# Gated cross-attention with an expert layer on eight cores: folding maxima and row sums on VectorE instead of TensorE

## The chip, the cores and the metric

The kernel runs on the 8 cores of one Trainium2 chip as one program, each core on its own slice of the data, without any exchange between cores. The metric is the device time in microseconds of the slowest core, as the median of the runs. The inputs are drawn once; all arithmetic is in 32 bits, and products are made of split operands, as told below.

## The reference

The function is one block of a vision-language model: a cross-attention of text tokens on image features, and a linear layer with a small mixture of low-rank experts, each added through a tanh gate.

```python
# x: (4, 256, 512), ctx: (4, 1601, 512), 32 query heads of 128 in 8 groups, 8 key/value heads
q = (layernorm(x) @ Wq + bq).reshape(B, L, 8, 4, 128)
k, v = split(ctx @ Wkv + bkv)                     # (B, 1601, 8, 128) each
scores = einsum('blkgd,bmkd->bkglm', q, k) / sqrt(128)
o = einsum('bkglm,bmkd->blkgd', softmax(scores), v).reshape(B, L, 4096)
x = x + tanh(g_xattn) * (o @ Wo + bo)
xf = layernorm(x)
p = softmax(xf @ W_router.T); the two largest, made to sum to 1, zero elsewhere -> combine
h = einsum('nd,erd->ner', xf, A_stack) * combine[..., None]
out = x + tanh(g_ffn) * (xf @ W_base.T + b_base + 2 * einsum('ner,eor->no', h, B_stack))
```

The softmax subtracts each row's maximum over the 1601 keys and divides by each row's sum.

## The kernel before, in words

**Tiling.** Each core has 128 tokens of one batch element and all 1601 keys of it. The work goes through 8 groups `g` (one key/value head and its 4 query heads). Scores are held transposed: keys on the 128 partitions, the 4 x 128 = 512 pairs of head and token along the free axis. So the keys make 13 tiles `kt` (12 of 128 and one of 65), and all softmax rows of a group are 512 columns. For every group there are: `keys` (4 chunks of 402 keys, 48 matmuls), `query` (12 matmuls, four transposes), `scores` (13 tiles of 3 matmuls of 512 columns), `values` (the same number), `project` (4 heads, 12 matmuls). `value_tile` (12 matmuls of 256 columns) makes the values of two groups at once, 13 tiles for a pair. Each product of 32-bit numbers is three matmuls of rounded halves "hi" and "lo" (`product`, L1096 to L1098): a, b become a_hi, a_lo, b_hi, b_lo. So each operand is split first: ScalarE writes hi (`k_hi`, `v_hi`, `q_hi`, `p_hi`, `o_hi`), and VectorE or GpSimd lo as the difference (`k_lo`, `v_lo`, `q_lo`, `o_lo` on VectorE; `p_lo` and the weights' splits on GpSimd).

**The softmax of a group.** ScalarE copies each score tile from PSUM to `scoresT` (`evict`, L477). VectorE takes the elementwise maximum over the tiles (`running_max`, L762), which leaves for each partition and column the maximum over 13 keys. What remains is the maximum over the 128 partitions. Before, TensorE transposes the four 128x128 blocks (`max_transposes`), VectorE reduces along the free axis (`row_max`, L766), and TensorE spreads the result over all partitions by four transposes of a broadcast column (`max_spread`); both go through PSUM bank 3. Then come `subtract_max` (L774, 8 steps of one or two tiles), the exponential on ScalarE (L492), `p_hi` (L508), `p_lo` (L360) and `values`. The sums go the same way: `running_sum` (L790) over the tiles into PSUM, the last one into `column_sum`, then `row_sums` (four transposes on TensorE), `row_inverse` on VectorE (L796, L799), `inverse_spread` (four transposes), a copy on ScalarE (`inverse_rows`, L487) and `normalise` (L804).

**The order.** Each engine has one queue, written out by hand as a list of calls for an even and an odd group, and separate lists for the beginning and for groups 6 and 7. An engine works strictly in its list's order; the calls wait for semaphores of other engines. Work of two groups is interleaved: while the softmax of group g runs on the other engines, TensorE makes keys, query and scores of g + 1. Limits of the interleaving: scores have a ring of three PSUM banks, tile kt waits for running maximum kt - 3 (`scores`); `evict` of (g + 1, kt) waits for `p_lo` and `running_sum` of (g, kt), as they read the same slot of `scoresT`; `pT` has four slots up to group 5, for group 6 one slot for each tile, those from tile 8 on lie on the memory of ctx and wait for the last keys and value tiles (`p_hi`). SyncE's queue loads the next weights as soon as the last reader of the buffer is done.

**The beginning.** ctx arrives in four chunks and is split by ScalarE (`ctx_hi`) and VectorE (`ctx_lo`, L722); VectorE also makes the statistics of x (L828) and `gated_residual` (acc, L821). `keep_warm` gives TensorE idle transposes while it waits for data.

Of the kernel before, what the change touches and what calls it, by code (L numbers as in the profile page):

```python
# [22 lines left out]
ALU = mybir.AluOpType  # L23
# [36 lines left out]
B_XT, B_Q = 6, 6  # L60

# [10 lines left out]
def build(nc, x, ctxT, g_xattn, g_ffn, Wq, biases_d, Wk, Wv, Wo, bo, WbT_d, b_base, RAT_d,  # L72
# [61 lines left out]
    rmax = sb("running_max", [P, QW])  # L134
    mrow = sb("row_max", [P, GQ])
# [67 lines left out]
    mt_mm, mr_s, mb_mm = sem("max_transposed"), sem("row_max_ready"), sem("max_spread")  # L203
# [4 lines left out]
    rc_s, rsum_s = sem("inverse_rows_ready"), sem("row_sum_ready")  # L208
    o_add = sem("o_accumulated")
# [111 lines left out]
    def _(pool):  # L321
# [61 lines left out]
        split_wk(0)  # L383
        scaled_bias()
        split_wv(0)
        clear_score_tail()
        x_rstds()
        for i in range(0, 2):
            split_wq(1, i)
        split_wk(1)  # L390

        for g in range(KVH - 2):
            if g % 2 == 0:
                split_wo(g, 0)
                for kt in range(0, 2):
                    p_lo(g, kt)
                split_wo(g, 1)
                for kt in range(2, 13):
                    p_lo(g, kt)
                for i in range(0, 2):  # L400
                    split_wq(g + 2, i)
                split_wk(g + 2)
                split_wv(g // 2 + 1)
            else:
                for kt in range(0, 6):
                    p_lo(g, kt)
                split_wo(g, 0)
                for kt in range(6, 8):
                    p_lo(g, kt)
                split_wq(g + 2, 0)  # L410
                for kt in range(8, 13):
                    p_lo(g, kt)
                split_wo(g, 1)
                split_wq(g + 2, 1)
                split_wk(g + 2)

        g = KVH - 2
        for i in range(0, 2):
            split_wo(g, i)
        for kt in range(0, 13):  # L420
            p_lo(g, kt)
        split_wo(g + 1, 0)
        for kt in range(0, 13):
            p_lo(g + 1, kt)
        split_wo(g + 1, 1)

# [8 lines left out]
    def _(act):  # L435
# [48 lines left out]
        def inverse_rows(g):  # L484
            act.wait_ge(rb_mm, g + 1)
            need(act, on_s, g)
# [36 lines left out]
        for i in range(0, 4):  # L523
            ctx_hi(*CTX_UNITS[i])
        k_hi(0, 0)
        for i in range(4, 6):
            ctx_hi(*CTX_UNITS[i])
        x_hi()
        for i in range(0, 4):
            first_wq_hi(i)  # L530
        ctx_hi(*CTX_UNITS[6])
        k_hi(0, 1)
        for u in range(0, 2):
            v_hi(0, u)
        ctx_hi(*CTX_UNITS[7])
        q_copy(0)
        q_hi(0)
        tanh_gates()
        ctx_hi(*CTX_UNITS[8])
        k_hi(0, 2)  # L540
        evict(0, 0)
        ctx_hi(*CTX_UNITS[9])
        for kt in range(1, 4):
            evict(0, kt)
        k_hi(0, 3)
        for kt in range(4, 9):
            evict(0, kt)
        v_hi(0, 2)
        for kt in range(9, 13):
            evict(0, kt)  # L550
        v_hi(0, 3)

        for g in range(KVH - 2):
            if g % 2 == 0:
                q_copy(g + 1)
                k_hi(g + 1, 0)
                q_hi(g + 1)
                for b in range(0, 2):
                    exp(g, b)
                for kt in range(0, 2):  # L560
                    p_hi(g, kt)
                exp(g, 2)
                for c in range(1, 3):
                    k_hi(g + 1, c)
                for kt in range(2, 4):
                    p_hi(g, kt)
                exp(g, 3)
                for kt in range(0, 2):
                    evict(g + 1, kt)
                p_hi(g, 4)  # L570
                exp(g, 4)
                k_hi(g + 1, 3)
                p_hi(g, 5)
                for b in range(5, 7):
                    exp(g, b)
                v_hi((g + 1) // 2, 4)
                for kt in range(6, 10):
                    p_hi(g, kt)
                exp(g, 7)
                p_hi(g, 10)  # L580
# [920 lines left out]
```

## Time and profile before

| | |
|---|---|
| runs of the kernel before | 414.69, 412.81, 414.31 us |
| median | 414.31 us |
| span of the profiled execution, slowest core | 396.2 us |
| its own time | only the span is recorded; the median is 18.1 us above it |
| spans of the 8 cores | 391.6 to 396.2 us |
| TensorE busy | 380.0 us (96%) |
| VectorE busy | 287.3 us (73%) |
| GpSimd busy | 269.2 us (68%) |
| ScalarE busy | 227.7 us (57%) |

The span goes from the first to the last instruction of the slowest core. "Busy" of TensorE is modelled from pipelined matmuls, whose durations overlap: the distance from one start to the next says what an instruction costs, not its own duration. Times in rows are microseconds from the start of the span; brackets at the end of a row of the timeline hold the idle time of the engine before it, and what ended it.

### The profile page before, as it was taken

Reading aid. Unit: us, or ns where it says so; the run is one execution under the profiler, and the core shown is the slowest. Engines: PE = TensorE matmul, PEld = TensorE weight load, DVE = VectorE, ACT = ScalarE, POOL = GpSimd, SP = SyncE. Lnnn points to the kernel's source line nnn. Section 1 sums busy time; section 2 is a strip of 40 time slices with the busy share of each in tenths; the row PEclk is TensorE's granted clock in tenths of the full one; section 3 lists DMA queues with packets and bytes.
Section 4 is the critical chain, followed back from the end, with each engine's and each line's share of the span. In section 5 each row is a group of like instructions: output and inputs, shape, how many; then the busy total and the mean of one; then the engine's idle time right before and its main releaser. Section 6 shows DMA issues by size and latency. Waiting matters only on the chain.

```text
span 396.2 us, 7418 instructions; the slowest of 8 cores (391.6 to 396.2 us)
## 1 busy us (share of the span) xinstructions
PE 380.0 (96%) x2145; PEld 330.6 (83%) x2145; DVE 287.3 (73%) x427; ACT 227.7 (57%) x384; POOL 269.2 (68%) x206
## 2 busy tenths in 40 slices
PE   7898999999999999999999999999999999989985
PEld 7897889977998889878998889878998889867772
DVE  1578669975697559975797559974897489989553
ACT  3264448853686428853686429852786348959400
POOL 3405616978299947978299957978389959669910
PEclk9999899999999999999999999999999999999999
DMA  7952020012400060012300061013300020250000
GB/s 187 300 199 101 28 108 19 10 55 74 153 12 2 1 213 10 19 53 90 136 18 0 0 214 28 1 55 115 124 2 1 2 106 3 77 218 2 0 2 26
DMA packets 7719, 27.38 MB, mean 69 GB/s; under 512 B 1152, under 2 KB 3200, under 8 KB 5504
## 3 DMA queue, kind: packets, MB, share of 16 engines
q1 hardware_dynamic: 7680, 26.92, 20.4%
q8 instruction: 18, 0.29, 0.3%
q14 instruction: 21, 0.17, 0.1%
HBM read 26.65 MB, written 0.26 MB: 68 GB/s over the span
## 4 chain that ended last, share of the span: by engine, by line
PE 80%; DVE 7%; issue 5%; ACT 3%; DMA 2%; POOL 1%; SPq 1%; DVEq 0%; ACTq 0%; POOLq 0%
PE psum L1096 26%; PE psum L1097 25%; PE psum L1098 25%; PE psum L1145 4%; DMA x_in<-in_x 2%; DVE running_max L762 1%; DVE ctx_lo L722 1%; DVE acc L821 1%; ACT scoresT L477 1%; POOL pT_lo L360 1%; DVE oT_lo L808 1%; ACT ctx_hi L439 1%; ACT pT_hi L508 1%; DVE psum L804 1%; DVE psum L790 0%
## 5 line engine op out<-in xcount | busy, mean ns | idle before, releaser
L360 POOL TENSOR_TENSOR pT_lo<-scoresT,pT_hi 128x512 fp32r<-128x512 f32 (+1 forms) x104 | 132.4, 1300 | 61.0 <-ACT pT_hi L508 60.6
L477 ACT ACTIVATE scoresT<-psum 128x512 f32<-128x512 f32 (+1 forms) x104 | 59.2, 594 | 37.8 <-PE psum L1098 31.9
L762 DVE TENSOR_TENSOR running_max<-psum,running_max 128x512 f32<-128x512 f32 (+1 forms) x88 | 60.5, 688 | 18.0 <-ACT scoresT L477 14.0
L508 ACT ACTIVATE pT_hi<-scoresT 128x512 fp32r<-128x512 f32 (+1 forms) x104 | 62.9, 628 | 17.9 <-PE psum L1098 15.8
L774 DVE TENSOR_TENSOR scoresT<-scoresT,psum 128x1024 f32<-128x1024 f32 (+1 forms) x64 | 63.7, 1012 | 7.2 <-PE psum L1145 7.2
L492 ACT ACTIVATE scoresT<-scoresT 128x1024 f32<-128x1024 f32 (+1 forms) x64 | 57.1, 895 | 16.2 <-DVE scoresT L774 16.0
L790 DVE TENSOR_TENSOR psum<-psum,scoresT 128x512 f32<-128x512 f32 x88 | 61.0, 694 | 3.5
L1096 PE MATMUL psum<-wv_hi,ctx_lo 128*128 128x256 f32 (+1 forms) x208 | 58.2, 280 | 0.0
L1097 PE MATMUL psum<-wv_lo,ctx_hi 128*128 128x256 f32 (+1 forms) x208 | 58.0, 279 | 0.0
L1098 PE MATMUL psum<-wv_hi,ctx_hi 128*128 128x256 f32 (+1 forms) x208 | 58.0, 279 | 0.0
L1096 PE MATMUL psum<-ctx_hi,wk_lo 128*128 128x402 f32 (+1 forms) x128 | 46.3, 362 | 3.9 <-DVE ctx_lo L722 3.9
L1097 PE MATMUL psum<-ctx_lo,wk_hi 128*128 128x402 f32 (+1 forms) x128 | 44.5, 348 | 0.0
L1098 PE MATMUL psum<-ctx_hi,wk_hi 128*128 128x402 f32 (+1 forms) x128 | 44.5, 348 | 0.0
L1096 PE MATMUL psum<-q_hi,k_lo 128*128 128x512 f32 (+1 forms) x104 | 42.2, 406 | 1.2 <-DVE running_max L762 1.2
L1096 PE MATMUL psum<-pT_hi,v_lo 128*128 128x512 f32 (+1 forms) x104 | 41.7, 401 | 0.0
L1097 PE MATMUL psum<-q_lo,k_hi 128*128 128x512 f32 (+1 forms) x104 | 41.2, 397 | 0.0
L1098 PE MATMUL psum<-q_hi,k_hi 128*128 128x512 f32 (+1 forms) x104 | 41.0, 395 | 0.0
L1097 PE MATMUL psum<-pT_lo,v_hi 128*128 128x512 f32 (+1 forms) x104 | 40.8, 393 | 0.0
L1098 PE MATMUL psum<-pT_hi,v_hi 128*128 128x512 f32 (+1 forms) x104 | 40.8, 392 | 0.0
L1097 PEld LDWEIGHTS psum<-wv_lo,ctx_hi 128*128 128x128 f32 (+1 forms) x208 | 38.3, 184 | 1.7
L1096 PEld LDWEIGHTS psum<-wv_hi,ctx_lo 128*128 128x128 f32 (+1 forms) x208 | 38.2, 184 | 1.4
L1098 PEld LDWEIGHTS psum<-wv_hi,ctx_hi 128*128 128x128 f32 (+1 forms) x208 | 38.2, 184 | 0.0
(133 smaller groups left out, 716.0 us busy)
## 6 DMA issues: line engine op xcount, KB each, us to landing
wq_raw<-in_Wq SPq DMA_DIRECT2D x8, 1024.0 KB, 5.8
wo_raw<-in_Wo SPq DMA_DIRECT2D x7, 1024.0 KB, 5.9
wk_raw<-in_Wk SPq DMA_DIRECT2D x8, 256.0 KB, 2.6
wv_raw<-in_Wv SPq DMA_DIRECT2D x4, 512.0 KB, 3.7
ctx_raw<-in_ctxT SPq DMA_DIRECT2D x4, 402.0 KB, 11.0
last_wo_raw<-in_Wo SPq DMA_DIRECT2D x1, 1024.0 KB, 6.1
WbT<-in_WbT SPq DMA_DIRECT2D x1, 1024.0 KB, 8.5
ctx_raw<-in_ctxT SPq DMA_DIRECT2D x4, 201.0 KB, 5.3
```

The source lines that it names most:

```text
L360: pool.tensor_tensor(lo[0:n, :], sT[0:n, kt, :], f32(hi[0:n, :]), ALU.subtract)\
L439: act.activation(ctx[0][:, ks, valid], ctx_raw[:, ks, valid], ACT.Copy).then_inc(c_hi, 1)
L477: act.activation(sT[0:n, kt, :], bank(kt % S_RING)[0:n, :], ACT.Copy).then_inc(s_ev, 1)
L492: act.activation(part, part, ACT.Exp).then_inc(ex_s, 1)
L508: act.activation(p_slot(g, kt)[0][0:n, :], sT[0:n, kt, :], ACT.Copy).then_inc(p_hi_s, 1)
L762: dve.tensor_tensor(rmax[0:n, :], bank(kt % S_RING)[0:n, :], so_far, ALU.max).then_inc(mx_s, 1)
L774: dve.tensor_tensor(part, part, bank(B_M)[0:n, :].unsqueeze(1) .to_broadcast([n, len(STEPS[b]), QW]), ALU.subtract).then_inc(sub_s, 1)
L790: dve.tensor_tensor(sum_bank(g) if kt < KT - 1 else csum[:, :], sum_bank(g), sT[:, kt, :], ALU.add)\
L1096: nc.tensor.matmul(o, a[1], b[0], start=first, stop=False)
L1097: nc.tensor.matmul(o, a[0], b[1], start=False, stop=False)
L1098: ins = nc.tensor.matmul(o, a[0], b[0], start=False, stop=last)
L1145: ins = nc.tensor.transpose(o, source, ident[:, :])
```

## The change

The folds over the 128 partitions move from TensorE to VectorE, for the maxima of all 8 groups and the sums of groups 0 to 6. VectorE's `transpose` of a 128x512 tile transposes each 32x32 block in place of the whole. The steps: `max_flip` (block transposes of the running maximum: SBUF to SBUF), `max_quadrant` (reduction over the 32 columns of each block: 128x512 to 128x16, to PSUM), `max_halves` (partitions 0 to 63 and 64 to 127 are swapped by two small copies and combined), `max_quarters` (the same for neighbouring 32 partitions, by four small copies), and `max_spread` (a block transposes of the 128x16 row, each element repeated 32 times, which lays the maximum of each column on all partitions, to PSUM bank 3). Each step waits for the one before by a semaphore on VectorE itself. The sums take the same path with `add`, and a `reciprocal` of the 128x16 row before the spread, which goes to `inverse_rows` in SBUF; the copy on ScalarE falls away. Group 7's sums keep TensorE's way.

```diff
+        def max_flip(g):
+            dve.wait_ge(mx_s, (KT - 1) * (g + 1))
+            fold_step(dve.transpose(flip[:, :], rmax[:, :]))
+
+        def quadrant(o, op):
+            folded()
+            fold_step(dve.tensor_reduce(o[:, 0:NB], flip[:, :].rearrange("p (b j) -> p b j", j=BLK), AX.X, op))
+
+        def halves(o, op):
+            quad, two = o[:, 0:NB], o[:, NB:2 * NB]
+            folded()
+            dve.tensor_copy(swap[0:64, :], quad[64:128, :])
+            fold_step(dve.tensor_copy(swap[64:128, :], quad[0:64, :]))
+            folded()
+            fold_step(dve.tensor_tensor(two, quad, swap[:, :], op))
+
+        def quarters(o, op):
+            two = o[:, NB:2 * NB]
+            folded()
+            for at, of in ((0, 32), (32, 0), (64, 96)):
+                dve.tensor_copy(swap[at:at + 32, :], two[of:of + 32, :])
+            fold_step(dve.tensor_copy(swap[96:128, :], two[64:96, :]))
+            folded()
+            fold_step(dve.tensor_tensor(full[:, :], two, swap[:, :], op))
+
+        def max_spread(g):
+            folded()
+            dve.transpose(bank(B_M).rearrange("p (b j) -> p b j", j=BLK),
+                          full[:, :].unsqueeze(2).to_broadcast([P, NB, BLK])).then_inc(mb_s, 1)
...
+        def inverse(g):
+            folded()
+            fold_step(dve.reciprocal(full[:, :], full[:, :]))
+
+        def inverse_spread(g):
+            folded()
+            dve.transpose(rrow[:, :].rearrange("p (b j) -> p b j", j=BLK),
+                          full[:, :].unsqueeze(2).to_broadcast([P, NB, BLK])).then_inc(inv_s, 1)
```

All lists of calls are written anew. On TensorE, the loop now takes an odd group and the even one behind it at once. Its order (the sets of transposes are gone from it):

```diff
+                keys(g + 1, 0)
+                query(g + 1)
+                keys(g + 1, 1)
+                query_transposes(g + 1)
...
+                scores(g + 1, 12)
+                for c in range(0, 2):
+                    keys(g + 2, c)
+                query(g + 2)
+                keys(g + 2, 2)
+                query_transposes(g + 2)
                 for h in range(0, 4):
                     project(g, h)
+                keys(g + 2, 3)
+                scores(g + 2, 0)
+                values(g + 1, 0)
...
+                scores(g + 2, 12)
+                for kt in range(4, 6):
+                    value_tile((g + 1) // 2 + 1, kt)
+                project(g + 1, 0)
+                value_tile((g + 1) // 2 + 1, 6)
+                for h in range(1, 4):
+                    project(g + 1, h)
+                value_tile((g + 1) // 2 + 1, 7)
```

In the last stage TensorE makes all scores of group 7 with the value tiles 8 to 12 between them, then all `values` of group 6, then all of group 7, then `row_sums(7)` and `project(6)`; before, values of 6 and the transposes for group 7's maximum stood among them, and row sums ahead of the last values tile. GpSimd splits both halves of `last_wo` behind the last `p_lo`; before, one half stood ahead of it.

In the beginning VectorE's order changes so:

```diff
-        for i in range(0, 2):
-            ctx_lo(*CTX_UNITS[i])
+        for i in range(0, 3):
+            ctx_lo(0, i)
         x_stats()
-        ctx_lo(*CTX_UNITS[2])
         x_mean_var()
-        ctx_lo(*CTX_UNITS[3])
+        ctx_lo(0, 3)
         x_var_eps()
         k_lo(0, 0)
-        ctx_lo(*CTX_UNITS[4])
         x_normalised()
...
+        k_lo(0, 1)
+        v_lo(0, 0)
+        for i in range(0, 2):
+            ctx_lo(2, i)
         q_bias(0)
-        k_lo(0, 1)
         q_lo(0)
+        gated_residual()
+        for i in range(0, 2):
+            ctx_lo(3, i)
+        for kt in range(1, 5):
+            running_max(0, kt)
         k_lo(0, 2)
-        ctx_lo(*CTX_UNITS[8])
-        gated_residual()
-        ctx_lo(*CTX_UNITS[9])
```

TensorE there has scores 4 and 5 and a value tile ahead of the last key chunk, where it had four score tiles ahead of it. GpSimd splits half of Wq[1], then Wk[1], then the other half.

## Rows read from the trace of the kernel before

**Rows 1.** The page, part 1: busy time, share of the span, instructions.

```profile
PE 380.0 (96%) x2145; PEld 330.6 (83%) x2145; DVE 287.3 (73%) x427; ACT 227.7 (57%) x384; POOL 269.2 (68%) x206
```

**Rows 2.** Spans and granted clock of the cores, the slowest and the fastest.

```profile
core 1: 396.2 us, clock 0.994
...
core 4: 391.6 us, clock 1.000
```

**Rows 3.** Stretches of the slowest core: busy time (instructions), granted clock, DMA share, GB/s.

```profile
57.50:100.00 42.50, 42.02 (x232) 36.33 (x231) 32.69 (x48) 26.78 (x45) 32.02 (x23) 1.00 0.17 61
...
188.80:235.00 46.20, 46.16 (x269) 40.94 (x268) 33.24 (x49) 27.42 (x46) 32.90 (x24) 1.00 0.19 61
235.00:277.30 42.30, 41.87 (x232) 36.58 (x231) 32.61 (x48) 26.75 (x45) 34.73 (x25) 1.00 0.18 60
...
321.00:360.00 39.00, 37.11 (x210) 31.90 (x209) 36.90 (x54) 29.80 (x52) 30.53 (x23) 1.00 0.22 78
```

**Rows 4.** TensorE's waits: line, releaser, us in total, times, longest.

```profile
PE psum L1096 <- DVE ctx_lo L722: 3.9, 3, 2.4
```

**Rows 5.** Timeline of TensorE around eight transposes: start, duration, line, operation.

```profile
188.67 0.60 PE L1145 MATMUL psum<-ident,q_nat 128*128 128x128 f32 x4
189.10 0.60 PE L1145 MATMUL psum<-ident,row_max 128*128 128x128 f32 x4
...
189.73 0.34 PE L1097 MATMUL psum<-ctx_lo,wk_hi 128*128 128x402 f32 x1
...
189.91 0.34 PE L1098 MATMUL psum<-ctx_hi,wk_hi 128*128 128x402 f32 x1
```

**Rows 6.** TensorE's timeline behind its longest stall, and the stretch 39 to 42.

```profile
40.13 0.67 PE L1096 MATMUL psum<-ctx_hi,wk_lo 128*128 128x396 f32 x1 [2.40 <-DVE ctx_lo L722]
...
40.92 0.53 PE L1098 MATMUL psum<-ctx_hi,wk_hi 128*128 128x396 f32 x1
41.25 0.53 PE L1096 MATMUL psum<-ctx_hi,wk_lo 128*128 128x396 f32 x1
...
39.00:42.00 3.00, 1.87 (x6) 1.91 (x7) 2.79 (x4) 0.00 (x0) 2.85 (x2) 0.66 0.02 5
```

**Rows 7.** Timelines of VectorE and GpSimd in the beginning.

```profile
35.36 2.89 DVE L821 SCALAR_TENSOR_TENSOR acc<-bo_rows,tanh_gates,x_in 128x512 f32<-128x512 f32 x1
...
34.75 2.94 POOL L339 TENSOR_TENSOR wq_lo<-wq_raw,wq_hi 128x1024 fp32r<-128x1024 f32 x1
```

**Rows 8.** VectorE's timeline: independent, dependent and small operations.

```profile
148.81 0.68 DVE L743 TENSOR_TENSOR q_lo<-psum,q_hi 128x512 fp32r<-128x512 f32 x1
149.41 0.68 DVE L774 TENSOR_TENSOR scoresT<-scoresT,psum 128x512 f32<-128x512 f32 x1
...
164.37 3.90 DVE L790 TENSOR_TENSOR psum<-psum,scoresT 128x512 f32<-128x512 f32 x5
...
171.39 0.18 DVE L799 RECIPROCAL row_inverse<-row_sum 128x4 f32<-128x4 f32 x1
171.49 0.69 DVE L750 TENSOR_TENSOR v_lo<-psum,v_hi 128x512 fp32r<-128x512 f32 x1
...
388.80 0.16 DVE L1072 RECIPROCAL f_small<-f_small 128x1 f32<-128x1 f32 x1
389.07 0.16 DVE L1073 TENSOR_TENSOR f_small<-f_small 128x1 f32<-128x1 f32 x1
...
390.40 0.29 DVE L1082 TENSOR_TENSOR f_hidden<-psum,f_small 128x128 f32<-128x128 f32 x1
```

**Rows 9.** Timelines around the last stage: TensorE, VectorE, GpSimd.

```profile
317.24 0.40 PE L1097 MATMUL psum<-q_lo,k_hi 128*66 128x512 f32 x1
...
317.47 0.39 PE L1098 MATMUL psum<-q_hi,k_hi 128*66 128x512 f32 x1
...
370.48 0.69 DVE L790 TENSOR_TENSOR column_sum<-psum,scoresT 128x512 f32<-128x512 f32 x1 [0.17 <-DVE psum L790]
...
356.18 16.63 POOL L360 TENSOR_TENSOR pT_lo<-scoresT,pT_hi 128x512 fp32r<-128x512 f32 x13 [3.42 <-ACT pT_hi L508]
```

More of the change, by code:

```diff
@@ L555, in _ @@
                 q_copy(g + 1)
[L556 to L558 removed]
+                for b in range(0, 3):
                     exp(g, b)
@@ new lines, in _ @@
+        max_quadrant(0)
+        max_halves(0)
+        k_lo(1, 0)
+        max_quarters(0)
+        max_spread(0)
+        for b in range(0, 3):
+            subtract_max(0, b)
+        k_lo(1, 1)
+        q_bias(1)
+        running_sum(0, 0)
+        q_lo(1)
+        running_sum(0, 1)
+        subtract_max(0, 3)
+        k_lo(1, 2)
+        running_sum(0, 2)
+        subtract_max(0, 4)
+        running_max(1, 1)
+        subtract_max(0, 5)
+        running_sum(0, 3)
+        k_lo(1, 3)
+        running_max(1, 2)
@@ L918, in _ @@
[L918 to L937 removed]
+                accumulate(g - 1)
@@ new lines, in _ @@
+                running_max(g + 1, 10)
+                inverse_spread(g)
+                normalise(g)
+                running_max(g + 1, 11)
+                o_lo(g)
+                running_max(g + 1, 12)
+                max_flip(g + 1)
+                max_quadrant(g + 1)
+                max_halves(g + 1)
+                max_quarters(g + 1)
+                v_lo((g + 1) // 2, 2)
+                max_spread(g + 1)
+                for b in range(0, 2):
+                    subtract_max(g + 1, b)
@@ L1362, in _ @@
+                project(g + 1, 0)
[3 more added lines that the diff above has]
+                value_tile((g + 1) // 2 + 1, 7)
+            else:
+                pass
         g = KVH - 2
+        keys(g + 1, 0)
         query(g + 1)
-        max_transposes(g)
+        keys(g + 1, 1)
         query_transposes(g + 1)
-        max_spread(g)
-        for c in range(0, 2):
+        for c in range(2, 4):
             keys(g + 1, c)
-        scores(g + 1, 0)
@@ L1382, in _ @@
-        values(g, 0)
-        for kt in range(8, 10):
-            scores(g + 1, kt)
-        row_sums(g)
-        for kt in range(10, 13):
-            scores(g + 1, kt)
-        for kt in range(1, 3):
-            values(g, kt)
-        max_transposes(g + 1)
-        max_spread(g + 1)
-        for kt in range(3, 10):
-            values(g, kt)
-        inverse_spread(g)
-        for kt in range(10, 13):
-            values(g, kt)
-        for kt in range(0, 6):
-            values(g + 1, kt)
```

819 lines of the change are left out of this document (411 added, 408 removed).

## The prediction

> **What bounds the kernel now.** I read the page's busy shares first: TensorE 96% busy, VectorE 73% [rows 1]. Then the cores [rows 2]: spans from 391.6 to 396.2 us, and the spread is all in the beginning, because from the first row maximum on every core takes the same time. Then the stretches from one row maximum to the next [rows 3]: 42.3 and 46.2 us for a pair of groups, TensorE busy to within 0.4 us of either, VectorE 33.24 and 32.61, so 65.9 us of 88.5. Only in the last stage (321 to 360) is VectorE nearly full too, 36.9 of 39.0. TensorE's largest wait for another engine's result is 3.9 us on ctx_lo, all of it in the beginning [rows 4]. So in the loop TensorE's instruction stream is the bound; in the last stage TensorE, VectorE and GpSimd are level; in the beginning a stall decides which core is slowest.
>
> **What one set of transposes costs on TensorE.** A modelled duration of 0.60 us says too little; the pitch counts. Eight transposes start at 188.67, the second matmul behind them at 189.73, where the pitch is 0.18 (189.73 to 189.91) [rows 5]. So eight cost 1.06 - 0.18 = 0.88 us, a set of four 0.44; I take 0.45 for a set alone, whose start is dearer. The change removes max_transposes and max_spread of 8 groups (16 sets) and row_sums and inverse_spread of 7 (14 sets). Up to the last score tile of group 6 that is 12 + 12 = 24 sets, **-10.8 us**. With them go TensorE's waits in the loop, together 1.8 us (stretch less busy time in [rows 3], over all six stretches from 57.5 to 321, of which three stand there): **-1.8 us**. Sets behind that point belong to the last stage, below.
>
> **What a fold costs on VectorE.** Independent 128x512 operations start 0.60 us apart (148.81, 149.41); five dependent ones take 3.90, so 0.80 apart; small independent ones start 0.10 apart (171.39, 171.49), dependent ones 0.27 (388.80, 389.07) [rows 8]. A maximum fold is flip, reduction, two copies, one combination, four copies, one combination, spread: 0.8 + 0.8 + 0.65 + 0.85 + 0.6 to 0.8 = 3.7 us. A sum fold has running maxima between its steps and a reciprocal more: 3.2 us. The block transposes don't stand in the trace. From below: 0.60 us, an ordinary 128x512 pass. From above: 1.2 us, a block array that fills and drains in turn, twice the streaming time of a 128x512 pass (dearer still is a rival). I take 0.60 to 0.70, because flip and spread are single passes over the same 128x512 elements, nearest to those rows. Whether a small operation with a PSUM operand is dearer isn't shown either; 128x128 with a PSUM source took 0.29 [rows 8], on the line of the others, so nothing to +0.1 us each.
>
> The Trainium skill, page "VectorE: DVE Perf Modes", section "The three transpose paths", gives 311 ns for a 128x128 bf16 block transpose on VectorE. Beside the 0.29 us of an ordinary 128x128 operation [rows 8] that reads as one element a cycle; the estimate from that page for 128x512 is 0.7 to 0.75 us, and the total would move by under 1 us.
>
> **The loop.** A pair of groups gets four folds (13.8 us) and loses two row_max and two row_inverse (3.0): 65.9 + 10.8 = 76.7 us of VectorE against 88.5 - 3.6 = 84.9 of TensorE. It fits on the mean, but not evenly. From the last scores of an odd group to those of the next, TensorE now has, at pitches of 0.23 us for 512 columns (317.24 to 317.47 [rows 9]), 0.18 for 402 and half of 0.23 for 256, keys 8.8 (48 matmuls), query 2.8 (12), query transposes 0.45, project 2.8, scores 9.0, values 9.0 (39 each) and four value tiles 5.5 (48): 38.3 us. VectorE has there two folds, 12 maxima, 13 sums, 8 subtractions, four k_lo, two v_lo, two oT_lo, normalise, accumulate and q, with the waits of dependent ones: 39 us. The ring of three score banks lets VectorE lag; score tile 12 needs maximum 9, which I find about 1.7 us early. In the other halves (45.2 against 38.5) it catches up. The max fold's chain has cover: from the last scores to values(g, 0) TensorE has 15 to 21 us of keys, query and project, the chain (eviction, maximum, fold, subtraction, exponential, pT_hi, pT_lo) takes 13 to 14. oT has to be ready 3.5 us after the last values and takes 3.1. Behind a late VectorE instruction stands everything on its queue, above all k_lo and q_lo, which TensorE's next scores need. I put **+2.5 us** for stalls of this kind (0 to 6).
> GpSimd's own load (wq, wo, wk, wv splits and 26 pT_lo, about 70 us a pair) stays under 85. ScalarE loses seven inverse_rows, which costs and gives nothing, as it isn't full.
>
> **The beginning.** On the slowest core acc (gated_residual), with both tensors in SBUF, starts at 35.36 and ends 2.89 us later, just behind GpSimd's wq_lo (34.75 to 37.69) [rows 7]; ctx_lo behind it is late, TensorE waits 2.40 us (start to start 2.75) and then runs some nine matmuls at a granted clock of 0.66 in the mean, so partly at 1.2 GHz, with a pitch of 0.33 in place of 0.18 [rows 6]. In the new order acc stands at about 30 us, before Wq[1] has landed and GpSimd is at work, and scores 4 and 5 with a value tile stand ahead of the last key chunk, so ctx_lo has some 3 us to spare. That gives back 2.6 + 1.3. ctx_lo(0, 2) no longer stands behind the statistics of x, and xn comes before the ctx_lo of chunk 1: about 1.2 us. Sum 5.1; as ctx_lo can still meet GpSimd's wq split I take **-4.7 us** (-1 to -6). A core that isn't caught (391.6) gains only 1 to 2 there, but the slowest core is what is timed.
>
> **The last stage.** From the last score tile of group 6 (317.47 + 0.23) to the end of column_sum of group 7 (370.48 + 0.69) are 53.5 us [rows 9]. Now value tiles 4 to 7 (5.5) and project(5) (2.8) stand behind that score tile and no longer ahead of it: **-8.3 us** ahead, and they come back here. VectorE then has: first maximum step and lag 2.3, fold of 6, subtractions, sums and k_lo, v_lo, q to the last maximum of group 7: 37.9 (pT_hi of tiles 8 to 12 waits for the last value tile, 31 us in, as their slots lie on ctx); fold of 7 3.8; subtractions, sums, the fold of the sums of 6 and normalise 19.2. Sum 63.2, against 53.5: **+9.7 us**, of it 8.3 moved work. TensorE alone would need 58. GpSimd's thirteen pT_lo (16.63 us [rows 9]) end level with it. The order at the end (row sums behind the last values, last_wo split behind pT_lo) gives **+0.4**.
>
> **The sum.** -10.8 - 1.8 + 2.5 - 4.7 - 8.3 + 9.7 + 0.4 = -13.0 us: a span of 396.2 - 13.0 = 383 us. Of the profiled execution only the span is known; the runs' median is 414.3, 18.1 us above it (launch and end, which the change doesn't touch, and the difference of executions), and I keep that distance: **401 us**.
>
> **The rivals.**
> - Slow block transposes, 1.2 us each: four more times 0.55 in each of the three short halves, where VectorE has no room (about +1.6 each after the slack), six in the last stage (+3.3): 401 + 8 = 409. For it: a transposed block needs all its rows first. Against: streaming passes of any kind take 0.60.
> - The orders don't fit: a chain in VectorE's queue is late in each group, and the 12.6 us of the loop are eaten by waits; what stays is the beginning, 410. For it: VectorE at 90% of a pair and above 100% in the short half. Against: each dependency I followed had 0.3 to 2 us to spare.
> - The flip waits for GpSimd, as acc did [rows 7]: nine flips in full places times some 0.5 us, less slack, 404. The Trainium skill, page "SBUF — State Buffer", section "Who interferes with whom", says that a VectorE instruction with at most one SBUF input outside the two-port modes doesn't contend with GpSimd, and that one with two does. By that rule this rival falls, and the rows of acc agree with its second half; no row here shows its first.
> - Slower than before: block transposes so dear that VectorE bounds every half. Each 0.1 us more costs 3 x 0.4 + 0.6 = 1.8 us past the slack of 5, so it decides from about 1.7 us a transpose; at 2.4 us (four streaming times) the short halves take 46, the last stage 73: 433 us. For it: nothing in the trace bounds them. Against: the same as above.
>
> **How the numbers follow.** My forecast with its own spread (397 to 405) 0.63, slow transposes 0.14, unfitting orders 0.12, the waiting flip 0.06, slower 0.05. The range takes the forecast and most of the first three: 396 to 409. This kernel can tell about 0.5% (2 us) from no change: faster 0.94, same 0.01, slower 0.05.
>
> **What would show it.** A 128x512 TRANSPOSE group at about 0.69 us; pitch of 0.27 in the folds; a pair of groups at 85 to 86 us; TensorE's waits on VectorE lines in the loop under 1 us a group; no 2.9 us acc and a last score tile of group 0 before 49; VectorE without idle time from there to the end in the last stage. Wrong would be: TRANSPOSE above 1 us, stretches that stay at 88, or a stall on ctx_lo as before.

## The result, and the profile after

| | kernel before | kernel after |
|---|---|---|
| median of the runs, us | 413.56 (412.62 to 414.69) | 386.25 (386.15 to 388.30) |
| ratio | | 0.933 [0.928, 0.938] |
| span of the profiled execution, slowest core, us | 396.2 | 384.6 |
| a timed run less its own slowest core's span, us | 1.5 to 1.6 (13 runs, below) | 1.6 |

The change makes the kernel 27.3 us faster; I had forecast 13 (401 us, range 396 to 409). The span came out as summed, 384.6 for 383. What failed is the step from the span to the time. As shown below, the kernel before is usually timed with a lowered TensorE clock on its slowest core and the kernel after is not; its few runs without one, among 32 on two chips, took 397.5, 398.0 and 399.0 us, so at full clock the change is worth 11 to 13 us.

The page, part 1, of the kernel after, to be held against [rows 1]:

```profile
PE 370.1 (96%) x2025; PEld 318.4 (83%) x2025; DVE 322.0 (84%) x577; ACT 221.9 (58%) x377; POOL 267.5 (70%) x206
```

TensorE has lost 120 matmuls, the 30 sets of four, and VectorE has gained 150 instructions and 34.7 us. TensorE is still 96% busy: the bound stayed where it was, with less to do.

The spans and granted clock of two cores of after, beside [rows 2] (the spans of all eight lie between these two): the spread has shrunk from 4.6 to 1.0 us.

```profile
core 3: 384.6 us, clock 0.996
...
core 6: 383.6 us, clock 0.996
```

The new groups on VectorE's list of instruction groups (line, engine, operation, out<-in, count | busy us, mean ns of one | idle before):

```profile
L794 DVE TENSOR_REDUCE psum<-block_transposed 128x16 f32<-128x512 f32 x15 | 10.3, 684 | 0.5
...
L824 DVE STREAM_TRANSPOSE psum<-row_of_four 128x512 f32<-128x512 f32 x8 | 5.8, 720 | 0.2
...
L842 DVE STREAM_TRANSPOSE inverse_rows<-row_of_four 128x512 f32<-128x512 f32 x7 | 4.9, 703 | 0.0
```

A block transpose of 128x512 takes 0.70 to 0.72 us, beside 0.68 to 0.69 for ordinary passes of that size [rows 8], with PSUM or SBUF as its output, and the small operations in PSUM 0.17 to 0.18, as the next fence shows. The flips stand in a fence further below.

One fold of a maximum on VectorE's timeline (start, duration), with a k_lo set between its steps:

```profile
49.12 0.71 DVE L786 STREAM_TRANSPOSE block_transposed<-running_max 128x512 f32<-128x512 f32 x1
49.93 0.69 DVE L794 TENSOR_REDUCE psum<-block_transposed 128x16 f32<-128x512 f32 x1
50.73 0.18 DVE L799 COPY swapped_row<-psum 64x16 f32<-64x16 f32 x1
50.92 0.17 DVE L800 COPY swapped_row<-psum 64x16 f32<-64x16 f32 x1
51.19 0.18 DVE L802 TENSOR_TENSOR psum<-psum,swapped_row 128x16 f32<-128x16 f32 x1
51.41 0.64 DVE L741 SCALAR_TENSOR_TENSOR k_lo<-psum,biases,k_hi 128x402 fp32r<-128x402 f32 x1
...
52.91 0.17 DVE L811 TENSOR_TENSOR row_of_four<-psum,swapped_row 128x16 f32<-128x16 f32 x1
53.19 0.73 DVE L824 STREAM_TRANSPOSE psum<-row_of_four 128x512 f32<-128x512 f32 x1
54.02 2.42 DVE L850 TENSOR_TENSOR scoresT<-scoresT,psum 128x512 f32<-128x512 f32 x3
```

Read the starts, not the durations: 0.8 us from transpose to reduction to first copy, 0.27 from the second copy to the combination that depends on it (50.92 to 51.19), 0.28 from the last combination to the spread (52.91 to 53.19). The fold takes 4.9 us from 49.12 to 54.02 with the k_lo in it.

To split the 11.6 us of span by place, I use the last score matmul of a group (its stationary side is 66 columns wide, so its rows are easy to find). TensorE's timeline of before, for groups 0, 1, 3 and 5; group 6 is in [rows 9], at 317.47:

```profile
51.63 0.40 PE L1098 MATMUL psum<-q_hi,k_hi 128*66 128x512 f32 x1
...
93.52 0.39 PE L1098 MATMUL psum<-q_hi,k_hi 128*66 128x512 f32 x1
...
182.32 0.39 PE L1098 MATMUL psum<-q_hi,k_hi 128*66 128x512 f32 x1
...
270.76 0.39 PE L1098 MATMUL psum<-q_hi,k_hi 128*66 128x512 f32 x1
```

and of after, for groups 0, 1, 3, 5 and 6:

```profile
46.97 0.40 PE L1219 MATMUL psum<-q_hi,k_hi 128*66 128x512 f32 x1
...
84.56 0.40 PE L1219 MATMUL psum<-q_hi,k_hi 128*66 128x512 f32 x1
...
170.00 0.40 PE L1219 MATMUL psum<-q_hi,k_hi 128*66 128x512 f32 x1
...
255.10 0.40 PE L1219 MATMUL psum<-q_hi,k_hi 128*66 128x512 f32 x1
...
293.73 0.40 PE L1219 MATMUL psum<-q_hi,k_hi 128*66 128x512 f32 x1
```

Group 0: 4.7 us earlier. Groups 1 to 3: 85.4 us for 88.8; groups 3 to 5: 85.1 for 88.4. Group 6: 23.7 us earlier. The stretches of after between these points show what bounds a pair: TensorE is busy throughout, and VectorE has 37.0 of 39.2 and 39.4 of 46.2 us (columns as in [rows 3]).

```profile
84.80:124.00 39.20, 38.65 (x203) 33.56 (x202) 37.05 (x68) 25.65 (x43) 35.02 (x26) 1.00 0.19 61
124.00:170.20 46.20, 46.17 (x263) 40.76 (x263) 39.42 (x72) 26.75 (x46) 32.22 (x24) 1.00 0.19 63
```

The last stage gives part of it back. The stretch from group 6's last score matmul to the end of column_sum, VectorE's timeline from the fold of group 7 to column_sum, and GpSimd's:

```profile
293.96:359.44 65.48, 60.35 (x302) 47.36 (x300) 60.32 (x107) 41.45 (x69) 49.36 (x36) 0.97 0.21 61
...
333.55 1.48 DVE L773 TENSOR_TENSOR running_max<-psum,running_max 128x512 f32<-128x512 f32 x2
335.14 0.71 DVE L786 STREAM_TRANSPOSE block_transposed<-running_max 128x512 f32<-128x512 f32 x1
...
339.43 2.42 DVE L850 TENSOR_TENSOR scoresT<-scoresT,psum 128x512 f32<-128x512 f32 x3
...
358.75 0.69 DVE L864 TENSOR_TENSOR column_sum<-psum,scoresT 128x512 f32<-128x512 f32 x1
...
342.11 16.26 POOL L366 TENSOR_TENSOR pT_lo<-scoresT,pT_hi 128x512 fp32r<-128x512 f32 x13 [8.91 <-ACT pT_hi L521]
```

column_sum ends 65.5 us after group 6's last score matmul (before 53.5). For the values of group 7, TensorE waits for GpSimd's pT_lo ten times, 4.0 us together: GpSimd sat idle for 8.9 us until the chain maximum, fold, subtraction, exponential, pT_hi reached it.

**What the timed runs show.** Each timed run has its cores' spans and mean granted clock. The two cores of a pair (0 and 1, 2 and 3, ...) show the same clock to within a few thousandths. On chip 4 (chips go by the numbers of the record, which gives none for the first result), the kernel before was timed 13 times and the unchanged kernel after 4 times (387.5 for 413.9 us). 28 of the 52 pairs of before stood at a mean clock of 0.91 to 0.93 with spans of 411.4 to 414.4 us, two more at 0.82 with 438, and 22 at 0.99 to 1.00 with 392 to 397. I call the 30 "low pairs". A run takes its slowest core, each of the 13 had such a pair, and each took 1.5 to 1.6 us more than its slowest span: 413.98 for 412.4, 415.91 for 414.4. The kernel before was also timed without a low pair, in one of 12 further runs on chip 4 (398.0 us) and two of seven on chip 15 (397.5 and 399.0). The profiled execution of before had none either [rows 2]; it was such an exception. For the runs of the first result only times are on record for before, no clocks; that they had low pairs is inferred from their 412.6 to 414.7 us. Of after, 1 pair of 16 was low (402.1 us), and none in the four runs of the first result.

### The profile page after: what moved, and what is told of

Read it like the earlier page. It is cut to its first block, busy times and chain, and to the rows that moved or that the text cites. A ratio compares the mean times of both kernels' runs of the same rounds, so it can differ in the third digit from the quotient of the medians.

```text
span 384.6 us, 7347 instructions; the slowest of 8 cores (383.6 to 384.6 us)
## 1 busy us (share of the span) xinstructions
PE 370.1 (96%) x2025; PEld 318.4 (83%) x2025; DVE 322.0 (84%) x577; ACT 221.9 (58%) x377; POOL 267.5 (70%) x206
## 4 chain that ended last, share of the span: by engine, by line
PE 65%; DVE 17%; issue 10%; ACT 3%; DMA 2%; POOL 1%; SPq 1%; DVEq 1%; ACTq 0%; POOLq 0%
PE psum L1217 21%; PE psum L1218 21%; PE psum L1219 21%; DVE scoresT L850 4%; DVE running_max L773 2%; DMA x_in<-in_x 2%; DVE psum L864 2%; PE psum L1266 1%; ACT pT_hi L521 1%; DVE v_lo L761 1%; ACT scoresT L505 1%; POOL pT_lo L366 1%; DVE swapped_row L808 1%; DVE psum L794 1%; DVE ctx_lo L733 1%
## 5 line engine op out<-in xcount | busy, mean ns | idle before, releaser
L490 ACT ACTIVATE scoresT<-psum 128x512 f32<-128x512 f32 (+1 forms) x104 | 61.1, 595 | 44.4 <-PE psum L1219 38.1
L505 ACT ACTIVATE scoresT<-scoresT 128x1024 f32<-128x1024 f32 (+1 forms) x64 | 55.9, 895 | 17.7 <-DVE scoresT L850 17.7
L850 DVE TENSOR_TENSOR scoresT<-scoresT,psum 128x1024 f32<-128x1024 f32 (+1 forms) x64 | 62.9, 1013 | 0.8
L521 ACT ACTIVATE pT_hi<-scoresT 128x512 fp32r<-128x512 f32 (+1 forms) x104 | 61.2, 623 | 2.3 <-PE psum L1219 2.0
L1217 PE MATMUL psum<-ctx_hi,wk_lo 128*128 128x402 f32 (+1 forms) x128 | 44.9, 351 | 1.2 <-DVE ctx_lo L733 1.2
```

The lines of the kernel that those rows point to most:

```text
L490: act.activation(sT[0:n, kt, :], bank(kt % S_RING)[0:n, :], ACT.Copy).then_inc(s_ev, 1)
L505: act.activation(part, part, ACT.Exp).then_inc(ex_s, 1)
L521: act.activation(p_slot(g, kt)[0][0:n, :], sT[0:n, kt, :], ACT.Copy).then_inc(p_hi_s, 1)
L850: dve.tensor_tensor(part, part, bank(B_M)[0:n, :].unsqueeze(1) .to_broadcast([n, len(STEPS[b]), QW]), ALU.subtract).then_inc(sub_s, 1)
L1217: nc.tensor.matmul(o, a[1], b[0], start=first, stop=False)
```

## The experiments

**What the edits of the span are worth.** Transposes put back on TensorE as dummies (28 sets of four), the folds alone, the orders alone. First the kernel after unchanged, as a reference on that chip.

> The changed kernel, unchanged, beside the kernel before on one chip, with the granted clock of all cores in each run. In the last pair of runs before's slower cores had stretches of 15 us with a granted clock of 0.81 (three or four of them in a core, mean clock 0.97) and took 400 us, where cores without them took 392 to 396. Theory 1 (clock): the changed kernel has fewer or none of these stretches (mean clock over 0.99 on every core), 386 us, so its gain here is the 12 us of my sum plus what the stretches cost before. Theory 2 (chip): the stretches belong to the chip and hit both kernels alike; then it takes 391 to 394.

387.5 us for 413.9, ratio 0.935 [0.927, 0.944]: as in the first result. The time is theory 1's, but before's stretches of low clock on this chip are not the short ones of the expectation; how long they are is shown further below.

> The changed kernel with four dummy transposes of the identity ahead of score tiles 0, 3, 6 and 9 of groups 1 to 7 (28 sets of four, written to the bank that the scores then overwrite). By the price of 0.45 us a set the span grows by 12.6 us, less what falls into waits of TensorE (in the last stage, where VectorE is late): 8 to 12.6. If the transposes are what brought the stretches of lower clock, they come back here and the time grows by 15 to 20.

```
             m = keys_in(kt) + keys_in(kt) % 2
+            if g >= 1 and kt in (0, 3, 6, 9):
+                for _ in range(4):
+                    nc.tensor.transpose(bank(kt % S_RING, P), ident[:, :], ident[:, :])
             product(bank(kt % S_RING)[0:m, :], [a[:, kt * P:kt * P + m] for a in kh],
```

395.9 us (387.5 unchanged): 28 sets cost 8.4 us, 0.30 each, within the 8 to 12.6 expected. Up to the last score matmul of group 6, where TensorE's stream is the bound, 24 sets cost 8.5 us (302.57 for 293.73, less 0.37 that this execution was already late in group 0), 0.35 each:

```profile
302.57 0.40 PE L1219 MATMUL psum<-q_hi,k_hi 128*66 128x512 f32 x1
```

Taking transposes off TensorE pays in the span, though a fifth less than the 0.45 I had read from [rows 5]. The two pairs of groups measured above say 0.40 (3.3 to 3.4 us less for 8 sets, of which 0.1 to 0.2 are waits), if all of the rest is put down to the sets. The low clock did not come back with the transposes: 1 pair of 16 was low (a run of 414.0 us).

> The folds alone: the lists of before, each row_max replaced by the whole fold on VectorE at its place, row_inverse of groups 0 to 6 too, the transposes on TensorE and inverse_rows gone. If the new order is only needed to keep the loop at TensorE's pace, this loses at each group's start: the fold stands in one piece ahead of k_lo and q_lo; I expect the span 3 to 8 us under before's. If folds alone carry the gain: 12 us under. If VectorE in a bad order bounds: no gain.

```
         def row_max(g):
-            dve.wait_ge(mt_mm, g + 1)
...
+            max_flip(g)
+            max_quadrant(g)
+            max_halves(g)
+            max_quarters(g)
+            max_spread(g)
...
                 query(g + 1)
-                max_transposes(g)
                 keys(g + 1, 0)
                 query_transposes(g + 1)
-                max_spread(g)
```

422.9 us, slower than before, where I expected 3 to 8 us less. 12 of 20 pairs are low; the other cores have spans of 408 to 412 us, some 15 more than before's 392 to 397. Their mean clock is 0.97 to 0.98, as it falls to 0.5 behind the longest waits (0.50 from 368 to 373 us on core 3, behind one of 6.8 us), so part of the 15 us is clock that the waits cost. TensorE's waits of its slowest core:

```profile
PE psum L1184 <- POOL pT_lo L366: 8.1, 4, 6.8
PE psum L1184 <- DVE v_lo L758: 5.7, 3, 2.8
```

> The orders alone: the lists of the changed kernel with the folds back on TensorE and their sets of transposes put into TensorE's list where their operands are ready. By my sum TensorE gets back 30 sets (13.5 us) and VectorE's last stage gets lighter; the beginning's gain stays: span 390 to 394, 4 us under before. If it is the order that avoids the stretches of lower clock, the mean clock is over 0.99 on all cores; if it is the absence of transposes, it is 0.97 on one die as before.

```
                 o_lo(g - 1)
-                max_quadrant(g)
-                max_halves(g)
-                max_quarters(g)
+                row_max(g)
...
             if g % 2 == 0:
+                max_transposes(g)
                 keys(g + 1, 0)
+                max_spread(g)
                 query(g + 1)
```

(The edit also puts values of group 6 and row sums back among the last stage's matmuls on TensorE, so there the order is not wholly the new one.) 414.8 us, ratio 1.002 [0.998, 1.006], where I expected spans of 390 to 394. Of its 40 pairs 1 is low; the other cores have 408.9 to 415.3 us, one of them 410.1 at a mean clock of 0.999. So the ratio of 1 is a coincidence: it sets before at the low clock against a kernel that is 13 us or more slower at full clock. By my reading of the lists, the new orders put v_lo late to make room for folds that are missing here; that TensorE waits for v_lo is shown:

```profile
PE psum L1126 <- DVE v_lo L766: 11.6, 6, 2.3
```

So neither half, in the one placement of each that was tried, gives anything in the span: without low pairs each is some 13 us or more slower than before, and the 7 us of loop and last stage came only with both together. My rival "the orders don't fit" is what happens to the folds in the old lists.

**Where the other 16 us come from.** The first pair of runs asked for the beginning on chip 1, where the clock behaved in another way.

> The kernel before, unchanged, to see the span of each core in each run. My sum of the changed kernel's span came out (383.2 against 384.6 us measured), the time did not (401 against 386.25), because the 18 us between the profiled span of before (396.2) and its runs (412.6 to 414.7) were kept as something outside the span. Theory A: they are inside the span: before's ordinary execution is some 411 us long on its slowest core, and the profiled one of 396.2 was an exceptional one; then the spans of this run lie at 410 to 413 on at least one core with a lower granted clock, and time less span is under 3 us. Theory B: they lie outside (launch): spans near 396, times near 413.

402.6 us. Each run took 1.5 to 1.6 us more than its own slowest span, so the distance lies inside the span, as theory A has it, and not in the launch (theory B). The 411 us of theory A did not show on this chip.

> Before with only two moves on VectorE in the beginning: ctx_lo(0, 2) ahead of the statistics of x, and gated_residual ahead of k_lo(0, 2) and the last two ctx_lo. If the beginning is worth what I put (4.7 us on the slowest core), the slowest core's first row maximum moves from 55.3 to about 51 and the time falls by 3 to 5 us. If whatever makes before's runs 18 us longer than its profiled span starts with the stall in the beginning (theory C), this run falls by far more, to about 396 to 400. If the lists of the loop are what matters, it falls by 5 us at most.

```
-        for i in range(0, 2):
+        for i in range(0, 3):
             ctx_lo(*CTX_UNITS[i])
         x_stats()
-        ctx_lo(*CTX_UNITS[2])
...
         q_lo(0)
+        gated_residual()
         k_lo(0, 2)
         ctx_lo(*CTX_UNITS[8])
-        gated_residual()
```

402.6 unchanged, 401.4 with the edit. Both are mixtures: on that chip the cores of one die lost clock in several short stretches (means of mostly 0.96 to 0.98), in both kernels alike, and those spans set the time (slowest cores 399 to 404). The pairs of the other die, near full clock, have 392.2 to 395.3 us with the edit (median of ten 394.5) and 393.3 to 399.2 without (median of 22 396.2): 1.7 us less, not the 3 to 5 I expected of the time. In the profiled executions the latest first row maximum of the eight cores starts at 52.1 us for 57.2, so the stall of a late core is gone. On the time the run says little, and nothing on theory C, as no pair stood at 0.93 here with or without the edit. That also shows that the stretch below isn't the same on every chip.

Then, on chip 4, where before loses its clock, the whole beginning exchanged between the kernels:

> The kernel before with the whole beginning of the kernel after (the lists of VectorE, ScalarE and GpSimd up to the first group), the loop and the folds as before. Theory: the order of the beginning decides whether a pair of cores falls to a granted clock of 0.81 right after the first burst of TensorE; then such pairs become rare (before: 30 of 52 pairs on one chip), and the time is that of the undisturbed cores less what the beginning saves, 391 to 396. Rival: the loop or the folds decide it; then about half of the pairs still fall to 0.81 and the time stays at 408 to 413.

```
-        for i in range(0, 2):
-            ctx_lo(*CTX_UNITS[i])
+        for i in range(0, 3):
+            ctx_lo(0, i)
         x_stats()
-        ctx_lo(*CTX_UNITS[2])
...
-            ctx_hi(*CTX_UNITS[i])
+            ctx_hi(0, i)
+        ctx_hi(1, 0)
```

The edit takes over more than the three lists that the expectation names: TensorE's order of group 0, its value tiles and scores, comes with them. 394.6 us for 413.9, ratio 0.952 [0.946, 0.959]; 1 low pair of 20 (and one at 0.957, in the same run of 419.8 us), where before had 28 of 48 in the same comparison. In the profiled execution all cores are at 0.999 to 1.000, the slowest at 392.1 us.

> The kernel after with the whole beginning of the kernel before, the loop, the folds and the end as after. Theory: low-clock pairs come back in about half of the pairs, the slowest core at 401 to 405 (16 to 18 us over the undisturbed cores, which stand at 386 to 390). Rival: it is the loop's; then the time is 386 to 390 with no pair at 0.81.

The same edit turned round, in the kernel after: 405.5 us, 10 low pairs of 24, at 403 to 404 us, the others at 386 to 392. One core of either kind:

```profile
core 1: 403.3 us, clock 0.926
core 2: 385.6 us, clock 0.996
```

The exchange works both ways, so the beginning carries 18 to 19 us, some 3 to 4 of them span, and neither the loop's orders nor the folds do. The other runs on chip 4 agree: with the old beginning 80 of 144 pairs were low (before 30 of 52 and 28 of 48, b_fold 12 of 20, a_oldbegin 10 of 24), with the new one 4 of 92 (a_same 1 of 16, a_tr 1 of 16, a_pefold 1 of 40, b_newbegin 1 of 20), with and without transposes on TensorE. What in the beginning? TensorE has two idle gaps there in the old order: 0.2 to 1.9 us ahead of the third part of group 0's keys (it waits for ctx_lo), and 0.5 us ahead of the transposes of x (it waits for xn). Each was filled with dummy matmuls in the kernel before:

> The kernel before with five more dummy matmuls ahead of the transposes of x, which fill TensorE's wait of about 0.5 us there. If that gap right ahead of the burst is what leads to the low clock, low-clock pairs become rare and the time is 394 to 399; if not, it stays at 408 to 414 (on a chip where the kernel before stands there).

```
         for kt in range(0, 2):
             value_tile(0, kt)
+        keep_warm(5)
         x_transposes()
```

413.9 us for 413.9; 31 low pairs of 48. The second gap alone is not it. Spans and clock of its cores:

```profile
core 1: 411.5 us, clock 0.928
core 2: 396.3 us, clock 0.995
core 3: 394.9 us, clock 1.000
core 4: 411.9 us, clock 0.928
```

This run is the best look at the low clock. Stretches of core 4 (stretch, length, busy us of TensorE, its loads, VectorE, ScalarE, GpSimd, then granted clock, DMA share, GB/s):

```profile
12.00:20.50 8.50, 7.76 (x64) 7.32 (x63) 6.16 (x9) 2.13 (x3) 4.22 (x5) 1.00 0.97 297
20.50:100.00 79.50, 77.77 (x393) 69.94 (x393) 56.35 (x78) 44.73 (x76) 41.54 (x29) 0.81 0.20 65
100.00:179.00 79.00, 79.00 (x397) 71.55 (x396) 52.94 (x77) 43.41 (x71) 51.70 (x37) 0.81 0.17 61
179.00:250.00 71.00, 70.55 (x397) 61.28 (x397) 48.48 (x73) 39.96 (x69) 51.98 (x37) 1.00 0.18 57
```

and the same of core 3, at full clock:

```profile
20.50:100.00 79.50, 77.29 (x441) 68.17 (x440) 58.75 (x83) 46.00 (x79) 45.24 (x31) 1.00 0.25 83
100.00:179.00 79.00, 78.17 (x446) 68.98 (x445) 62.25 (x92) 51.67 (x87) 60.71 (x44) 1.00 0.15 49
```

The clock falls to 0.81 at 20.5 us, just as the keys of group 1 begin, stays there for about 159 us while the load is the same as afterwards, and comes back. "PE busy" can't show it, since the slower matmuls fill the time: 77.77 and 77.29. The count shows it: 790 recorded matmuls for 887. So does the pitch; the query's matmuls on core 4,

```profile
28.12 0.43 PE L1096 MATMUL psum<-wq_hi,xT_lo 128*128 128x512 f32 x1
28.38 0.43 PE L1097 MATMUL psum<-wq_lo,xT_hi 128*128 128x512 f32 x1
```

and on core 3,

```profile
28.06 0.39 PE L1097 MATMUL psum<-wq_lo,xT_hi 128*128 128x512 f32 x1
28.29 0.39 PE L1098 MATMUL psum<-wq_hi,xT_hi 128*128 128x512 f32 x1
```

start 0.26 us apart for 0.23. Of 159 us some 17 are lost (11% fewer matmuls), which is the difference of the two spans.

> The kernel before with 14 more dummy matmuls (58 for 44) ahead of the keys of group 0, which fill TensorE's wait of 1 to 1.6 us before that group's third part. If that idle time some 5 us ahead of the burst is what leads to the low clock, low-clock pairs become rare and the time is 394 to 399; if not, 408 to 414.

```
         keys_part(0, 0, 1)
-        keep_warm(44)
+        keep_warm(58)
         keys_part(0, 0, 2)
```

397.8 us for 413.9, ratio 0.961 [0.956, 0.965]; 1 low pair of 20, the others at 392.1 to 396.9 us, which are before's own spans at full clock. TensorE's waits of the slowest core in the stretch from 12 to 24 us are down to the one for xn (two of the other cores keep 0.4 us for ctx_lo):

```profile
PE psum L1145 <- DVE xn L840: 0.5, 1, 0.5
```

One constant changed takes 16 us, and 397.8 is what the kernel before costs when its clock holds: its profiled span, 396.2, and 1.6 us.

Three runs more, on chip 15 (before there 413.3; 7 low pairs of 28), asked how far the gap explains it:

> The kernel before with VectorE's beginning alone from the kernel after (the third and fourth quarter of the context's first rows split ahead of the statistics of x and the residual); ScalarE and GpSimd as before. The whole new beginning took the low clock away (1 of 20 pairs of cores for 28 of 48). If VectorE's order does it, low-clock pairs are rare here too and the time is 392 to 397; rival: it needs ScalarE's order, then half the pairs stay at 0.93 mean clock and the time is 408 to 414.

```
         q_lo(0)
-        k_lo(0, 2)
-        ctx_lo(*CTX_UNITS[8])
         gated_residual()
-        ctx_lo(*CTX_UNITS[9])
-        for kt in range(1, 4):
+        for i in range(0, 2):
+            ctx_lo(3, i)
+        for kt in range(1, 5):
             running_max(0, kt)
+        k_lo(0, 2)
```

397.6 us, no low pair of 16, with VectorE's order of the beginning alone. It takes the xn gap away and leaves the ctx_lo gap, at up to 1.8 us on single cores. On before's odds here (7 of 28, in five of its seven runs) 4 low pairs would have been expected, so four runs without one are a sign and no proof. b_newbegin is the firmer case: all its profiled cores wait 0.5 to 1.4 us for ctx_lo at that place, and none is low. So the ctx_lo gap by itself doesn't bring the low clock about, just as filling the xn gap doesn't take it away.

> The kernel after with 14 dummy matmuls fewer (30 for 44) ahead of the third part of the keys of group 0: TensorE's wait there grows from about 1 us to about 2.5 us, and nothing else changes. If a longer wait there is enough to bring the low clock back, pairs at a mean clock of 0.92 to 0.93 return and the time is 401 to 404; if the wait alone does not decide, it stays at 386 to 388.

```
-        keep_warm(44)
+        keep_warm(30)
```

396.4 us: two runs of 388.8 and 390.2, two of 402.6 and 403.2 with a low pair each, 2 of 16. The gap is now 1.8 to 3.8 us long; the pairs that aren't low have spans of 383.4 to 388.6 us. The kernel after unchanged had 1 low pair of 32 on other occasions and wasn't timed on this chip, so 2 of 16 doesn't show that the longer gap brings the low clock back, and it does show that such a gap seldom does. Neither expectation (401 to 404 or 386 to 388) holds as a whole.

> The kernel after with 14 more dummy matmuls (58 for 44) there: it fills the wait of about 1 us. The last low-clock pairs (1 of 16) should go; the time is 385 to 387, no faster than the kernel after, since the wait is only filled. If the dummy matmuls run past the data, up to 1 us slower.

387.2 us (386.7 to 387.5), no low pair of 16. The edit fills the gap on six of the eight profiled cores (0.3 and 1.1 us are left on the others). That costs or gains nothing, within 0.3% of the unchanged kernel; it may spare it the rare low pair, which 16 pairs can't show.

## Why the prediction was right in the span and wrong in the time

The terms, against the rows:

| step | forecast, us | measured, us |
|---|---|---|
| beginning, slowest core | -4.7 | -4.7 (51.63 to 46.97) |
| 24 sets of transposes, 0.45 each | -10.8 | -9.7 (0.40 each) |
| TensorE's waits in the loop gone | -1.8 | -1.8 |
| new stalls in the loop | +2.5 | +1.0 |
| value tiles and project moved behind | -8.3 | -8.5 (what remains of the sum below) |
| all of it up to group 6's last score | -23.1 | -23.7 |
| last stage | +9.7 | +12.0 |
| order at the end | +0.4 | +0.1 |
| span | -13.0 | -11.6 |
| distance of the time from the span, after | 18.1, as before | 1.6 |

- **Transposes on VectorE.** 0.70 to 0.72 us, a step above the 0.60 to 0.70 I took and where the estimate from the Trainium skill, page "VectorE: DVE Perf Modes", section "The three transpose paths", stood (0.7 to 0.75). The rivals of 1.2 us and of 1.7 us and more fall.
- **GpSimd and the flip.** All eight flips take 711 to 715 ns, also while GpSimd reads two tensors in SBUF, as at 127.40. The row of acc is the other side: out of GpSimd's way at 30.57 it takes 0.74 us, for 2.89 in [rows 7]. Both agree with the rule I cited from the page "SBUF — State Buffer", section "Who interferes with whom", of the Trainium skill: one SBUF input doesn't contend, two do.

```profile
L786 DVE STREAM_TRANSPOSE block_transposed<-running_max x8: 711/711/715, 49.1 to 335.1; 128x512 f32<-128x512 f32 x8
...
127.20 2.40 POOL L345 TENSOR_TENSOR wq_lo<-wq_raw,wq_hi 128x1024 fp32r<-128x1024 f32 x1
...
127.40 0.71 DVE L786 STREAM_TRANSPOSE block_transposed<-running_max 128x512 f32<-128x512 f32 x1
...
30.57 0.74 DVE L897 SCALAR_TENSOR_TENSOR acc<-bo_rows,tanh_gates,x_in 128x512 f32<-128x512 f32 x1
```

- **The loop.** A pair of groups at 85.1 to 85.4 us was forecast at 85 to 86. A set was worth 0.40, not 0.45, and the stalls 1.0 us, not 2.5 (the stretches between the last score matmuls less TensorE's busy time: 1.8 us before, 1.0 after). Two small misses that cancel. The split of the 23.7 us among the terms is good to about 1 us: at the 0.35 us a set of the dummies (a_tr) the sets are worth 8.4, and the last line of the five, which is only what remains, 9.8.
- **The last stage** was mis-sized by 2.3 us, in three terms: the last maximum of group 7 ends 41.1 us behind the point, for 40.2; its fold takes 4.4 us from end of maximum to first subtraction (335.03 to 339.43), for 3.8; and the rest 20.0 for 19.2. I had VectorE without idle time there; it has 60.3 of 65.5 us busy, and GpSimd's thirteen pT_lo, which I had level with VectorE, are what TensorE waits for. That the span came out at 384.6 for 383.2 is partly luck: the sets (1.1 us too dear) and the last stage (2.3 us too cheap) erred one way, the stalls (1.5 us too many) and two smaller terms the other.
- **The failed step** is the one that reads "the runs' median is 414.3, 18.1 us above it (launch and end, which the change doesn't touch, and the difference of executions), and I keep that distance". The sentence names the difference of executions and then keeps it for a changed kernel, without a row to say why it should stay. The part for launch and end is 1.6 us. The other 16.5 were a state of the clock which, on chip 4, before has in over half of its core pairs and so in nearly every run, and which after has almost never. It hangs on the beginning (b_newbegin, a_oldbegin). The clue was in the data: a span and a median 4.6% apart with no low clock in the profile are a sign that the profiled execution wasn't like those timed, and that the change was to be priced for a kernel at two clocks. With 1.6 us for the ends, the same sum gives 385 us.

**What stays open** is why the new beginning keeps the clock up. Two different edits of before do so (58 dummies ahead of the third keys part; VectorE's new order, though with four runs only), a third (filling 0.5 us ahead of x's transposes) doesn't, and a longer gap in after had 2 low pairs of 16. Among the cores of one run, those with the low clock have no longer gaps than the others: in b_warm_x, between 12 and 24 us, core 0 (low) didn't wait for ctx_lo at all, core 4 (low) 0.7 us and core 3 (full) 1.7. Core 4's line, then core 3's:

```profile
PE psum L1096 <- DVE ctx_lo L722: 0.7, 1, 0.7
...
PE psum L1096 <- DVE ctx_lo L722: 1.7, 1, 1.7
```

So filling the ctx_lo gap of before shifts the odds (28 of 48 to 1 of 20), but no gap length decides for a core. What the parts of ScalarE, GpSimd and TensorE in the new beginning would do alone wasn't tried.

## What to carry to other kernels

Before adding a kernel's timed distance to a profiled span, ask what is in it: hold a timed run against the slowest core's span of that same execution (here 1.6 us apart), and if the median stands much further from the profiled span than that, look for a clock state that a timed run has and the profile hasn't; a change in the beginning may then be worth more than all of its instructions. Moving a cross-partition fold from TensorE to VectorE paid here only with the lists rebuilt around it: each half alone lost some 13 us or more even without low pairs, both together won 7. And in a stretch where TensorE looks 98% busy in both, count its matmuls or read their pitch, as busy time hides a lower clock.

## What the runs showed of the hardware that I had not expected

- The granted clock has a level of 0.81 beside 1.0 and 0.5 (0.50 from 40 to 41 us in the profile of before, behind the stall of [rows 6]). In before it begins with the first dense keys of group 1 and lasts about 159 us (20.5 to 179 on core 4 of b_warm_x), for two cores of a pair at once, and matmuls of 512 columns then start 0.26 us apart for 0.23. The Trainium skill, page "TensorE: Matmul & The Clock Gate", Part 1, tells of a peak-current limit that takes the clock to 13 of 16 pulses (0.8125) in kernels that run on all cores, the whole die at once and for as long as the load lasts. The level agrees; its reach and end don't: pairs of one die differ here (cores 0 and 1 at 0.928, 2 and 3 at 0.995 and 1.000), and the clock is back at 1.00 from 179 us on, under the same load. The measurement decides. That the cause is current is the page's, and no run here shows it.
- It differs by chip: 30 of 52 pairs and then 28 of 48 of the kernel before on chip 4, 7 of 28 on chip 15, and none of 44 on chip 1, where shorter stretches at a lowered clock took its place.
- Fourteen dummy matmuls of 128 columns in a gap of 0.2 to 1.9 us were worth 16 us (b_warm_k, 1 low pair of 20 for 28 of 48).
